# Gate weights issued ahead of the memsets, shifted rows copied within SBUF, and the first group's rows gathered first and transposed two per tile

**Profiler page.** One profiled execution on the slowest core, in us unless ns is written; L12 is line 12 of the kernel. 1 busy time (PEld: TensorE's weight loads), 2 busy tenths in 40 slices (PEclk: granted clock), 3 DMA queues, 4 the chain that ended last, 5 costly groups with the idle time before them and its releaser, 6 DMA issues.

```text
span 1269.4 us, 27725 instructions; the slowest of 8 cores (1235.4 to 1269.4 us)
## 1 busy us (share of the span) xinstructions
PE 1043.7 (82%) x7792; PEld 596.5 (47%) x7792; DVE 816.6 (64%) x1929; ACT 447.0 (35%) x893; POOL 544.5 (43%) x481
## 2 busy tenths in 40 slices
PE   2758777777787777774389999899999999989997
PEld 1545555555555555662244344344444445444443
DVE  2787888888888888667324546447364564736556
ACT  2536555656666656563143021020201202021120
POOL 5776766667776677852463011110111110111104
PEclk9879999999999999887699999899899999989999
DMA  9756222122222221515677989869969688995955
GB/s 166 202 71 132 77 76 76 47 71 62 76 76 77 76 69 60 101 51 108 151 204 168 116 102 112 113 84 127 130 86 124 89 125 115 129 134 65 132 108 233
DMA packets 94614, 137.15 MB, mean 108 GB/s; under 512 B 7945, under 2 KB 74313, under 8 KB 94354
## 3 DMA queue, kind: packets, MB, share of 16 engines
q0 software_dynamic: 78064, 94.73, 49.8%
q1 hardware_dynamic: 16418, 40.65, 10.3%
HBM read 181.42 MB, written 26.89 MB: 164 GB/s over the span
## 4 chain that ended last, share of the span: by engine, by line
PE 50%; DVE 16%; DMA 14%; issue 7%; DVEq 5%; ACT 3%; POOL 3%; another core or an unknown queue 1%; ACTq 1%; POOLq 0%
PE bank L596 21%; DMA w<-we 13%; PE bank L623 8%; PE bank L381 6%; DVEq L817 3%; ACT arena L632 3%; PE bank L606 2%; DVE arena L816 2%; POOL w L1059 2%; PE bank L356 2%; DVE arena L758 2%; PE bank L339 2%; PE bank L364 2%; DVE arena L745 2%; PE bank L372 1%
## 5 line engine op out<-in xcount | busy, mean ns | idle before, releaser
L596 PE MATMUL bank<-w,arena 128*128 x1216 | 298.1, 391 | 13.4 <-ACT arena L632 12.2
L623 PE MATMUL bank<-w,arena 128*128 x1216 | 270.2, 379 | 2.1 <-issue 2.1
L948 DVE TENSOR_SCALAR arena<-bank,arena 128x128 bf16<-128x128 bf16 x608 | 130.7, 277 | 219.2 <-PE bank L606 193.3
L738 ACT CAST arena<-bank 128x512 bf16<-128x512 f32 x152 | 89.1, 586 | 484.8 <-PE bank L596 482.8
L958 DVE TENSOR_TENSOR arena<-bank,arena 128x512 f32<-128x512 f32 x304 | 209.8, 692 | 69.3 <-PE bank L623 68.6
L632 ACT CAST arena<-bank 128x512 bf16<-128x512 f32 (+4 forms) x416 | 206.2, 571 | 46.6 <-PE bank L339 43.5
L623 PEld LDWEIGHTS bank<-w,arena 128*128 128x128 bf16 x1216 | 115.7, 98 | 144.3 <-issue 11.7
L596 PEld LDWEIGHTS bank<-w,arena 128*128 128x128 bf16 x1216 | 116.2, 100 | 131.9 <-issue 29.2
L1054 POOL TENSOR_TENSOR arena<-arena 128x1024 bf16<-128x1024 bf16 x80 | 162.4, 2046 | 0.0
L780 DVE TENSOR_TENSOR arena<-bank,arena 128x512 bf16<-128x512 f32 (+1 forms) x192 | 113.6, 607 | 70.3 <-PE bank L356 65.0
L1065 POOL DMA_DIRECT2D w<-we x64 | 47.7, 782 | 216.3 <-PE bank L623 215.0
(11 more groups left out here) (160 smaller groups left out, 1249.3 us busy)
## 6 DMA issues: line engine op xcount, KB each, us to landing
w<-we POOLq DMA_DIRECT2D x128, 512.0 KB, 20.0
arena<-x SPq DMA_DIRECT2D x32, 512.0 KB, 5.8
x_s<-arena SPq DMA_DIRECT2D x16, 512.0 KB, 3.4
xr_s<-arena SPq DMA_DIRECT2D x16, 260.0 KB, 2.1
arena<-xr_s SPq DMA_DIRECT2D x16, 260.0 KB, 2.8
x2n_s<-arena SPq DMA_DIRECT2D x16, 256.0 KB, 2.0
w<-wwT POOLq DMA_DIRECT2D x8, 256.0 KB, 12.6
w<-woT POOLq DMA_DIRECT2D x8, 256.0 KB, 11.6
```

Source lines behind the costliest of these rows:

```text
L596: m = e.matmul(pk[b][:, :], xsT[:, k, s * 128:(s + 1) * 128], w1[k][:, bass.ds(x, 512)], start=(k == 0), stop=(k == KC - 1))
L623: m = e.matmul(pk[b][:, :], h1T[:, s, f], w2[2 * f + half][:, bass.ds(x, 512)], start=(f == 0 and g > 0), stop=(f == 3))
L738: e.copy(h1[:, s % 2], pk[b]).then_inc(emptied[b], 1)
L948: m = v.tensor_scalar(h1T[:, s, f], pkb[b][:, f * 128:(f + 1) * 128], b1c[:, g % 2, f, s:s + 1], 0.0, ALU.add, ALU.max)
```

**Timings so far.**

| what | value |
|---|---|
| time, median of 3 runs | 1288.26 us (1263.64 to 1364.24) |
| the profiled execution's own time | 1270.97 us |
| its span, slowest core | 1269.4 us (cores: 1235.4 to 1269.4) |
| busy on that core | PE 1043.7 us (82%), DVE 816.6 (64%), POOL 544.5 (43%), ACT 447.0 (35%) |
| chain that ended last | PE 50%, DVE 16%, DMA 14%, issue 7% |
| largest lines of the chain | PE L596 21%, DMA w<-we 13%, PE L623 8%, PE L381 6% |

**Computes.**

```python
x = x + attn(_layernorm(x))        # attn itself adds its own input: x + (o*gate) @ W_out.T
x = x + ffn(_layernorm(x))

# attn, per head:
v    = xf @ W_write.T
gate, beta = sigmoid(xf @ W_gate.T), sigmoid(xf @ W_beta.T)
decay = -exp(A_log) * softplus(xf @ W_alpha.T + dt_bias)
rk = xf / norm(xf)                 # rows, normed by head
wk = rk shifted down by one row    # wk[0] = 0
M  = strict_lower((wk*beta) @ wk.T * exp(dec_i - dec_j))
A  = inverse(I + M)                # triangular
# then a scan over chunks with the state S (128 x 128 by head)

# ffn: each row goes through the one expert that has the largest logit
out = sum_e mask_e * (relu(x @ We1[e] + be1[e]) @ We2[e] + be2[e])   # 4 experts, 1024 -> 4096 -> 1024
```

**Patch.** On GpSimd the identity and the gate weights are issued ahead of the two memsets, with a semaphore of its own for the gate weights; TensorE waits for the identity at the start and for the gate weights only ahead of the first gate product. ScalarE evaluates one logarithm at the very start. The shifted rows are copied from SBUF to SBUF by two DMAs (127 rows of the chunk itself, and the last row of the chunk before), without the DRAM tensor; ScalarE gets a wait that keeps it from overwriting a row still to be copied. The one-hot of the routing is made in two halves, and TensorE's products with the first half may start ahead of the second. In the first group all 19 gathers of normalized rows are issued ahead of all 19 residual gathers, and TensorE transposes (and ScalarE copies out) two tiles per step while there are any, where it did one.

```diff
--- before.py
+++ after.py
@@ -76,7 +76,6 @@
     for k, v in host_constants().items():
         din(k, v.shape)
     out_d = nc.dram_tensor("out", [T, D], F32, kind="ExternalOutput").ap()
-    xr_d = nc.dram_tensor("xr_s", [T + 1, 1040], U16, kind="Internal").ap()
     x2_d = nc.dram_tensor("x2_s", [T, D], F32, kind="Internal").ap()
     x2n_d = nc.dram_tensor("x2n_s", [T, D], BF16, kind="Internal").ap()
     be1_d = nc.dram_tensor("be1_s", [8, 4096], BF16, kind="Internal").ap()
@@ -225,12 +224,12 @@
             b, j = unit[name]
             return emptied[b], j + 1
 
-        d_c, d_bl, d_bs, d_z = sem("d_c"), sem("d_bl"), sem("d_bs"), sem("d_z")
-        d_up, d_id, d_ww, d_wo, d_wr = sem("d_up"), sem("d_id"), sem("d_ww"), sem("d_wo"), sem("d_wr")
+        d_c, d_bl, d_bs = sem("d_c"), sem("d_bl"), sem("d_bs")
+        d_up, d_id, d_wg, d_ww, d_wo, d_wr = sem("d_up"), sem("d_id"), sem("d_wg"), sem("d_ww"), sem("d_wo"), sem("d_wr")
         d_x = [sem("d_x0"), sem("d_x1")]
         d_re = [sem("d_re0"), sem("d_re1")]
         d_sh = [sem("d_sh0"), sem("d_sh1")]
-        d_xr, d_x2, d_x2n = sem("d_xr"), sem("d_x2"), sem("d_x2n")
+        d_x2, d_x2n = sem("d_x2"), sem("d_x2n")
         d_w1, d_w2, d_be1, d_be2 = sem("d_w1"), sem("d_w2"), sem("d_be1"), sem("d_be2")
         d_xg = [sem("d_xg%d" % i) for i in range(NSTG)]
         d_yg = [sem("d_yg%d" % i) for i in range(5)]
@@ -259,7 +258,8 @@
                 e.dma_start(t, dr[n]).then_inc(d_c, 16)
             e.dma_start(xb[:, 1], dr["x"][128:256]).then_inc(d_x[1], 16)
             e.wait_ge(g_set, 1)
-            e.dma_start(xr_d[0:1], Sb.rearrange("p b h i -> p (b h i)")[0:1, 0:1040].bitcast(U16)).then_inc(d_z, 16)
+            e.dma_start(xsh[0:1, 0].bitcast(U16),
+                        Sb.rearrange("p b h i -> p (b h i)")[0:1, 0:1040].bitcast(U16)).then_inc(d_sh[0], 16)
             for it in range(-2, NCH + 2):
                 a, o, c = it + 2, it - 1, it + 3
                 if it == 0:
@@ -283,13 +283,12 @@
                     e.dma_start(xre[:, o % 2], dr["x"][o * 128:(o + 1) * 128]).then_inc(d_re[o % 2], 16)
                 if a < NCH:
                     e.wait_ge(a_xln, a + 1)
-                    e.dma_start(xr_d[a * 128 + 1:a * 128 + 129], xr[:, a % 2].bitcast(U16)).then_inc(d_xr, 16)
-                    e.wait_ge(d_xr, 16 * (a + 1))
-                    if a == 0:
-                        e.wait_ge(d_z, 16)
                     if a >= 2:
                         e.wait_ge(g_kdw, a - 1)
-                    e.dma_start(xsh[:, a % 2].bitcast(U16), xr_d[a * 128:(a + 1) * 128]).then_inc(d_sh[a % 2], 16)
+                    if a:
+                        e.dma_start(xsh[0:1, a % 2].bitcast(U16),
+                                    xr[127:128, 1 - a % 2].bitcast(U16)).then_inc(d_sh[a % 2], 16)
+                    e.dma_start(xsh[1:128, a % 2].bitcast(U16), xr[0:127, a % 2].bitcast(U16)).then_inc(d_sh[a % 2], 16)
                 r = it - 2
                 if 0 <= r < NCH:
                     e.wait_ge(a_x2n, r + 1)
@@ -393,7 +392,7 @@
 
         def prog_tensor(e):
             e.wait_ge(g_set, 1)
-            e.wait_ge(d_id, 32)
+            e.wait_ge(d_id, 16)
             for it in range(-2, NCH + 1):
                 n, b_, d, a = it, it + 1, it - 1, it + 2
                 okn, okb, okd, oka = 0 <= n < NCH, 0 <= b_ < NCH, 0 <= d < NCH, a < NCH
@@ -474,6 +473,8 @@
                     e.wait_ge(*is_out("xT", a))
                     b, j = place("s", "G", a)
                     e.wait_ge(emptied[b], j)
+                    if a == 0:
+                        e.wait_ge(d_wg, 16)
                     for k in range(KC):
                         m = e.matmul(pk[b][:, 0:24], xT[:, ap, k], wg[:, k], start=(k == 0), stop=(k == KC - 1))
                     m.then_inc(filled[b], 1)
@@ -549,6 +550,8 @@
             b, j = place("s", "ID", 0)
             e.wait_ge(emptied[b], j)
             for n in range(NCH):
+                if n == NCH // 2:
+                    e.wait_ge(v_op, 2)
                 m = e.matmul(pk[b][:, 0:57], ohp[:, n], rhs57[:, n].rearrange("p c s -> p (c s)"),
                              start=(n == 0), stop=(n == NCH - 1))
             m.then_inc(filled[b], 1)
@@ -580,13 +583,11 @@
                     m = e.matmul(pk[b][:, f * NT:(f + 1) * NT], be1s[:, f * 128:(f + 1) * 128], oh8[32:40, :, 0],
                                  start=True, stop=True)
                 m.then_inc(filled[b], 1)
-                if g == 0:
-                    pe_gathered(e, 0)
                 for s in range(NT + 1):
                     if s < NT:
                         if g == 0:
-                            if s + 1 < NT:
-                                pe_gathered(e, s + 1)
+                            for t in range(2 * s, min(2 * s + 2, NT)):
+                                pe_gathered(e, t)
                             e.wait_ge(*is_out("xs", s))
                         b, j = place("f", "h1", g, s)
                         e.wait_ge(emptied[b], j)
@@ -648,6 +649,7 @@
 
         def prog_scalar(e):
             e.wait_ge(d_up, 16)
+            e.activation(l2, up20, AF.Ln)
             for it in range(-2, NCH + 2):
                 n, b_, d, a = it, it + 1, it - 1, it + 2
                 okn, okb, okd, oka = 0 <= n < NCH, 0 <= b_ < NCH, 0 <= d < NCH, a < NCH
@@ -666,6 +668,9 @@
                     e.activation(ee[:, b_ % 3], pk[b][:, 0:24], AF.Exp).then_inc(emptied[b], 1)
                 if oka:
                     e.wait_ge(v_q9, a + 1)
+                    if a >= 2:
+
+                        e.wait_ge(d_sh[1 - a % 2], 32 * ((a - 1) // 2 + 1))
                     e.activation(l9[:, a % 2], q9[:, a % 2], AF.Ln, scale=float(2.0 ** 40))
                     e.drain()
                     e.activation(sta[:, a, 0:1], l9[:, a % 2, 8:9], AF.Exp, scale=-0.5, bias=up20)
@@ -728,11 +733,10 @@
                     act_out(e, qeT[:, b_ % 2], flatb, "QE", b_)
                     act_out(e, Q0, flatb, "Q0", b_)
             e.wait_ge(v_idx, 1)
-            act_out(e, xsT[:, :, 0:128], flatb, "xs", 0)
             for g in range(FG):
                 for s in range(NT):
-                    if g == 0 and s + 1 < NT:
-                        act_out(e, xsT[:, :, (s + 1) * 128:(s + 2) * 128], flatb, "xs", s + 1)
+                    for t in range(2 * s, min(2 * s + 2, NT) if g == 0 else 0):
+                        act_out(e, xsT[:, :, t * 128:(t + 1) * 128], flatb, "xs", t)
                     b, j = unit["h1", g, s]
                     e.wait_ge(filled[b], j + 1)
                     e.copy(h1[:, s % 2], pk[b]).then_inc(emptied[b], 1)
@@ -1034,8 +1038,9 @@
             v.drain()
             v.tensor_add(slp, slt, sidf)
             v.drain()
-            v.tensor_tensor(ohp, col(slp), iota[:, None].broadcast_to([128, NCH, 128]),
-                            ALU.is_equal).then_inc(v_op, 1)
+            for n in (0, NCH // 2):
+                v.tensor_tensor(ohp[:, n:n + NCH // 2], col(slp)[:, n:n + NCH // 2],
+                                iota[:, None].broadcast_to([128, NCH // 2, 128]), ALU.is_equal).then_inc(v_op, 1)
             b, j = unit["ID", 0]
             v.wait_ge(filled[b], j + 1)
             v.tensor_copy(eft.rearrange("p a s -> p (a s)"), pk[b][:, 0:57]).then_inc(emptied[b], 1)
@@ -1071,14 +1076,14 @@
                                  bounds_check=T - 1, oob_is_err=False).then_inc(d_yg[s // 4], 16)
 
         def prog_gpsimd(e):
+            e.dma_start(identb, dr["c_ident"]).then_inc(d_id, 16)
+            e.dma_start(wg, dr["wgbaT"].rearrange("(k p) c -> p k c", p=128)).then_inc(d_wg, 16)
             e.memset(S, 0.0)
             e.memset(Sb.rearrange("p b h i -> p (b h i)"), 0.0).then_inc(g_set, 1)
-            e.dma_start(identb, dr["c_ident"]).then_inc(d_id, 16)
-            e.dma_start(wg, dr["wgbaT"].rearrange("(k p) c -> p k c", p=128)).then_inc(d_id, 16)
             for k in range(KC):
                 e.dma_start(ww[k], dr["wwT"][k * 128:(k + 1) * 128]).then_inc(d_ww, 16)
             e.wait_ge(d_c, 16 * 7)
-            e.wait_ge(d_id, 32)
+            e.wait_ge(d_id, 16)
             for it in range(-2, NCH + 1):
                 n, b_, d, a = it, it + 1, it - 1, it + 2
                 okn, okb, okd = 0 <= n < NCH, 0 <= b_ < NCH, 0 <= d < NCH
@@ -1105,7 +1110,7 @@
                         for k in range(KC):
                             e.dma_start(wo[k], dr["woT"][k * 128:(k + 1) * 128]).then_inc(d_wo, 16)
                     e.wait_ge(*is_out("DS", b_))
-                    e.wait_ge(d_sh[bp], 16 * (b_ // 2 + 1))
+                    e.wait_ge(d_sh[bp], 32 * (b_ // 2 + 1))
                     s = scl[:, bp]
                     x, xs = xr[:, bp], xsh[:, bp]
                     rn, rs = x[:, 1024:1040].bitcast(F32), xs[:, 1024:1040].bitcast(F32)
@@ -1152,11 +1157,8 @@
                 e.indirect_dma_start(out=stage[:, s % NSTG], out_offset=None, in_=x2n_d[:],
```

(7 more changed lines are left out.)

**After the run.** The edit cost 2.0% of the run time.

The kernel takes 1289.76 us (median, 1287.2 to 1294.34) against 1275.95 us of the kernel before, run beside it; the ratio is 1.0201, 95% interval 1.0158 to 1.0243. Whatever the kernel, some executions fall into a slower state, and ratios leave these out, so they are not quotients of the medians (the two quickest executions of the kernel before took 1263.54 and 1263.64 us). The kernel after is slower by about 2%, where 1255 us had been forecast.

The account below looks back on a forecast made before the run. The prediction put the path to the end through the start and the first FFN group, with slack in the shifted-row copy. Gains of 4 and 11 us, about 15 to 16 off the profiled 1270.97, gave 1255 us, range 1240 to 1278.

Parts of the forecast that it names:

- a shifted row is used one iteration after it is written: Attention loop: saving the shifted rows' round trip through memory takes no wait off the steady path; nothing was counted.
- The early gate weights: Start: weights issued about 2.7 us earlier; first gate product 3 to 5 us earlier, 4 us taken off the end.
- The one-hot in two halves: Routing's one-hot: splitting it saves under half a microsecond.
- The first group: First FFN group: transposing two tiles ahead and no residual gathers between the rows give 11 us, carried to the end.
- some 16 us: First FFN group: what the phase holds over its TensorE work, of which 11 us were expected back.
- The forecast's own case for a loss: First FFN group: residual gathers in one block delay next group's weights and first additions; 20 us lost, 1290 us.

**Why the prediction was wrong.**

**Main cause.** The forecast counted nothing for the new way of the shifted rows, because "a shifted row is used one iteration after it is written". That step failed. It holds in the steady loop, where the loss does not grow, and not at the first chunk, where no earlier iteration hides the transfer. There the rows' way through DRAM was already waited for in the kernel before (1.02 us), and the new transfer is slower: one copy of 127 rows of 2080 bytes takes 33.73 us. GpSimd waits 21.93 us for it and first uses the rows at 45.74 instead of 28.78 us, TensorE waits 22.01 us for GpSimd, the first gram products (the chunk's scaled rows with one another) start at 53.64 instead of 36.56 us, and the routing, 570 us later, still starts 16 us late. Cutting the same copy into 112 and 15 rows brought the profiled execution from 1289.91 to 1260.58 us (median 1270.21); cutting it into 113 and 14 rows brought it back to 1289.58 (median 1289.83). With everything else but the gathers' new order in place, the kernel was at 1.0010 of the time before with the rows through DRAM (0.9944 to 1.0076) and at 1.0179 with the copy of 127 rows (1.0096 to 1.0262). The copy accounts for nearly all of the measured 2%: in the profiled executions the eight cores end 16.1 us later on average than before, and 15.9 us of that are there when the routing's products start.

That the copy moves nearly one packet at a time can be seen in the DMA packet records of the trace. On core 7 of the kernel after, its 127 packets are spread over 27.8 us for the first chunk and over 11.9 to 12.8 us for all later chunks but one (21.5 us); the packets' own times add up to some 12 us each time, so in those later chunks 1.0 of them is in flight on average, and 0.43 for the first chunk. With 112 and 15 rows, on core 5 of that kernel, the same 127 packets take 2.9 us for the first chunk, 4.3 of them in flight, and 1.5 to 3.0 us for all later chunks but one (7.9 us). So the count of rows takes the copy from 1.5 to 3.0 us to about 12 us, which the steady loop hides, and something at the start of the kernel from 12 to 27.8 us; that this is the write weights that load then is likely and was not tried alone. Busy time of the kernel after by stretch (PE, PEld, DVE, ACT, POOL; granted clock, DMA share, GB/s):

```profile
12.00:28.00 16.00, 6.81 (x34) 4.53 (x35) 5.59 (x22) 5.51 (x12) 6.35 (x10) 1.00 1.08 170
28.00:45.00 17.00, 0.72 (x9) 0.30 (x7) 0.36 (x2) 1.04 (x3) 0.00 (x0) 0.61 0.60 114
```

In 28 to 45 us, where the engines wait for this copy and the x load behind it, the 16 DMA engines together are busy 0.60 of the time: the copy is not short of total bandwidth. The Trainium skill, page "DMA: Bandwidth & Descriptors", section "Why a DMA increments its semaphore by 16 and not by 1", says that a copy issued from SyncE is spread over the largest number of engines up to 16 that divides its row count, and names 127 rows as a case of one engine. The trace agrees with it: the first chunk's packets took 2.9 us with 112 and 15 rows and 25.8 us with 113 and 14.

**The early gate weights.** Forecast: the first gate product 3 to 5 us earlier, and 4 us off the end. The first half is right: the first gate product moved from 18.47 to 14.52 us, nearly all of it because the transposes ahead of it no longer wait for the gate weights (the row that they read is begun only 0.36 us earlier, at 10.56 instead of 10.92 us). The second is not, because the forecast stopped at that wait. In the kernel before, GpSimd's first use of the shifted rows already waited for their way through DRAM (1.02 us), right behind. With the rows through DRAM again and the rest of the change kept, the first chunk's store takes 7.71 and its load 8.29 us, and the gram products start at 36.01 us instead of 36.56: half a microsecond is what the early weights give alone. The early weights and the copy in 112 and 15 rows together give 4 us there (32.15 us), and the routing starts 7 us ahead of before on average of the cores. The one-hot in two halves was to save under half a microsecond; TensorE's wait ahead of its products went from 11.73 us to 10.66 and 0.48 us.

**The first group.** Forecast: gathering all rows first and transposing two tiles ahead takes ScalarE's copy out of each tile's chain, and gives 11 of some 16 us back. The rows read ahead show 12.2 us of waiting for that copy; no run shows the 16. The mechanism was half right: TensorE's wait for ScalarE's copy fell from 12.2 to 0.9 us. But on cores 4 to 7 another wait takes its place, and on core 7 the phase (from the routing's products to the first product of the second phase) took 85.2 instead of 73.5 us. TensorE's timeline on core 7 of the kernel after, 660 to 681 us:

```profile
659.80 0.50 PE L572 MATMUL bank<-arena 128*128 128x128 bf16 x2
661.56 0.22 PE L572 MATMUL bank<-arena 128*128 128x128 bf16 x1 [1.25 <-issue]
...
665.25 0.59 PE L597 MATMUL bank<-w,arena 128*128 x1 [1.98 <-issue]
666.73 0.58 PE L597 MATMUL bank<-w,arena 128*128 x1 [0.90 <-issue]
668.93 0.58 PE L597 MATMUL bank<-w,arena 128*128 x1 [1.62 <-issue]
...
680.61 0.59 PE L597 MATMUL bank<-w,arena 128*128 x1 [1.60 <-issue]
```

Eight products that make one tile take 16 us here (665.25 to 681.20), where a tile takes 1.89 us a little later. The profile shows nothing that they wait for. It begins at 660 us, when the first residual gather is issued (660.60 us), and ends some 3 us after the fifteenth, the last of the first run of them (issued at 678.37 us). The DMA engines are full meanwhile on core 7 (first two rows), but they are as full on core 0 under its residual gathers, where TensorE stays busy (last two rows):

```profile
660.00:670.00 10.00, 2.64 (x8) 0.69 (x7) 0.00 (x0) 0.00 (x0) 7.85 (x9) 0.67 0.94 108
670.00:680.00 10.00, 2.34 (x4) 0.52 (x5) 0.00 (x0) 1.01 (x1) 7.49 (x8) 0.50 1.01 305
```

```profile
660.00:670.00 10.00, 9.95 (x89) 6.23 (x89) 3.21 (x16) 8.00 (x10) 7.77 (x8) 1.00 0.93 214
670.00:680.00 10.00, 9.95 (x62) 5.17 (x62) 4.52 (x22) 2.92 (x5) 7.57 (x9) 1.00 1.02 281
```

On core 7 the granted clock is still 1.00 from 660 to 661.5 us and 0.50 of full speed (the lower of the two levels, 1.2 GHz) from 664 us on, after TensorE has gone idle, so it follows the stall. On core 0 TensorE's products in this phase waited 0.4 us for issue. With the copy cut into 112 and 15 rows, the phase took 57.5 us on average of cores 0 to 3 and 82.4 us on cores 4 to 7 with the gathers' new order, and 58.8 and 76.2 us with the old one. Over all kernels that were run, the average on cores 4 to 7 was 81.7 to 84.4 us with the new order and 74.2 to 80.6 us with the old one. So on the cores that end last the new order gave nothing back and cost some 5 us of this phase; what that costs the end is not settled (with the copy of 127 rows the ratio was 1.0201 with the new order and 1.0179 with the old one, and the intervals overlap).

The forecast's own case for a loss named the block of residual gathers, as a delay of the next group's weights and of the first additions, and put the time at 1290 us. That the measured time is 1289.76 us is luck: most of the loss lies at the start, and in the first group TensorE itself slows down beside the gathers. Why it does is open. One reading was that its instructions wait behind the gathers' data. The Trainium skill, page "Runtime: NRT & Kernel Launch", section "Instruction fetch mechanics", says that each engine's instructions come by DMA in blocks of 16 KiB. The profile agrees in size (84 packets of instructions, 1.38 MB), but the packet records do not bear the reading out: between 660 and 681 us a single such packet starts on core 7, at 670.27 us, it takes 0.92 us where the median is 0.94 us, and the products come at the same pace before and after it.

**Range.** The forecast of 1255 us with a range of 1240 to 1278 us had a loss in mind in the first group only. No price was put on a transfer that the diff replaced by another of a different shape.

**What to carry to other kernels.**

A change of a transfer is to be priced where nothing hides it, at the first iteration, even if the steady loop has slack; what it lands later there than the old one goes to the end (17 us at the first use of the rows here, 16 us at the routing). Shifting rows by a partition leaves 127 rows: cut such a copy so that each part has a count of rows with a large divisor up to 16 (112 and 15 here). Here the uncut copy cost some 21 us, five times the 4 us that the start was to save. When one wait of a start is shortened, look for the next wait behind it on the same path before counting the gain.

**What the runs showed of the hardware.**

- One row decides: for the first chunk the packets of copies of 112 and 15 rows took 2.9 us, and those of 113 and 14 rows 25.8 us, with the copies holding the chain for 31.53 us.
- A copy of 127 rows of 2080 bytes within SBUF took 11.9 to 12.8 us in the steady loop (21.5 us once) and 27.8 us at the kernel's start, from its first packet to its last.
- Issues on SyncE behind the slow copy were slow too: that of the next load of x took 15.86 us, that of the router's weights 16.66 us, where the kernel with 112 and 15 rows needed 0.46 and 0.59 us. Transfers from SyncE landed later as well: the stores of the normalized rows took 6.1 us in the median with the copy of 127 rows and 2.0 us with 112 and 15.
- Beside the residual gathers, TensorE on core 7 started one product every 1.5 to 2.9 us for 16 us with nothing in the profile to wait for. The gaps of this kind, 610 to 715 us, came to 10.7 to 17.5 us a core on cores 4 to 7 and to 0.2 to 0.9 us on cores 0 to 3, though the DMA engines of core 0 were as full (0.93 and 1.02 from 660 to 680 us).
